# Two more query chunks of image 0 from raw weights, and image 1's first query chunk ahead of the last output tile

## What was changed

All 8 chunks of image 0 are made from raw weights, so the split query weights are wanted only in image 1, and their making is moved behind image 0's gram. Only the first two inverse columns are still picked by VectorE; the other six come from rows that ScalarE scales (`inverse_row`) and TensorE turns into columns by a matmul with a column of ones (`turn_inverse`), copied by ScalarE (`inverse_column`). The last quarter of the tokens is scaled on GpSimd (`last_scale`) and no longer on VectorE. `mean(n1, 0)` goes behind `k_tile(0, 0)`. In image 1 the first query chunk is issued before image 0's last output tile, and its softmax goes before the last residual.

```diff
...
     return slice(q * FT, q * FT + FT)
+
+
+def piece(t):
+    return min(t // 2, FIRST - 1)
+
+
+def of_piece(q):
+    return slice(2 * q, 2 * q + 2) if q < FIRST - 1 else slice(2 * q, CHUNKS)
...
+            def last_scale():
+
+                pool.wait_ge(inv_row_r, 2)
+                pool.wait_ge(n0.sq_added, 4)
+                pool.wait_ge(xs0, 3)
+                add(squares0[2][:, :, within(3)], xc[:, :, quarter(3)],
+                    r0[:, within(3)].unsqueeze(1).broadcast_to((P, J, FT)), ALU.mult).then_inc(xs0, 1)
+
             def weight_low(part, ks=range(2)):
                 col = slice(COLUMN[part], COLUMN[part] + C)
                 for k in ks:
                     pool.wait_ge(w_hi_r[part], 2 * k + 2)
-                    add(wq_lo[:, rows(k), col], scaled[part][:, rows(k), :], wq_hi[:, rows(k), col],
+                    add(wq_lo[:, rows(k), col], scaled(part, k), wq_hi[:, rows(k), col],
                         ALU.subtract).then_inc(w_lo_r[part], 1)
...
             first_low(1)
-            weight_low(Q_PART, (0,))
+            last_scale()
             first_low(2)
-            weight_low(Q_PART, (1,))
             first_low(3)
+            weight_low(K_PART)
             pool.wait_ge(x1_in, 16)
             channel_pair(n1, xb[:, 1, :, :], 0)
             channel_sum(n1, 0)
-            weight_low(K_PART)
             channel_pair(n1, xb[:, 1, :, :], 1)
...
                 k_low(0, j)
+            weight_low(Q_PART)
             for h in range(2):
...
                 copy(xn_hi[:, rows(c), :, :], chunks(squares0[min(c, 2)][:, :, within(c)])).then_inc(xhi0, 1)
+
+            def inverse_row(q):
+                act.wait_ge(n0.inv_dev, q + 1)
+                copy(first_guess_row(q)[0], var0[q], scale=-0.5 * X_SCALE).then_inc(inv_row_r, 1)
+
+            def inverse_column(q):
+
+                act.wait_ge(inv_turned, q)
+                ts = of_piece(q)
+                copy(inv_col[:, ts], nbank[:, 0:ts.stop - ts.start], scale=C / (P * X_SCALE)).then_inc(inv_col_r, 1)
...
                 by = un_scale(Q_PART)
-                if b == 0 and t < RAW:
-                    act.wait_ge(inv_col_r, t // 2 + 1)
+                if b == 0:
+                    act.wait_ge(inv_col_r, piece(t) + 1)
                     by = inv_col[:, t:t + 1]
...
             q_high(0, 1)
-            weight_high(Q_PART, (0,))
+            inverse_row(1)
+            inverse_column(1)
+            q_exps(0, 2)
             first_high(1)
-            q_exps(0, 2)
             first_guess(2)
             q_exps(0, 3)
             q_high(0, 2)
+            inverse_row(2)
             weight_bound(K_PART)
             first_high(2)
-            weight_high(Q_PART, (1,))
+            inverse_column(2)
             q_high(0, 3)
...
             act.wait_ge(w_lo_r[K_PART], 2)
-            square(n1, xc, sq_c1, 0)
             k_tile(0, 0)
             k_high(0, 0)
+            square(n1, xc, sq_c1, 0)
             gram_high(0)
+            weight_high(Q_PART)
             square(n1, xc, sq_c1, 1)
...
-            def first_inverse(q):
+            def first_inverse():
+                newton(n0, var0[0], 0, LN_C_EPS, first_guess_row(0))
+                dve.wait_ge(n0.inv_dev, 1)
+                picked = first_guess_row(0)[1].rearrange("p (k n) -> p k n", k=2)
+                stt(picked, var0[0].rearrange("p (k n) -> p k n", k=2), -0.5,
+                    ident[:, :].unsqueeze(1).broadcast_to((P, 2, P)), ALU.mult, ALU.mult).then_inc(on_diagonal, 1)
+                dve.wait_ge(on_diagonal, 1)
+                nc.vector.reduce_sum(inv_col[:, rows(0)], picked, AX.X).then_inc(inv_col_r, 1)
+
+            def late_newton(q):
                 newton(n0, var0[q], q, LN_C_EPS, first_guess_row(q))
-                dve.wait_ge(n0.inv_dev, q + 1)
-                picked = first_guess_row(q)[1][:, 0:FT].rearrange("p (k n) -> p k n", k=2)
-                stt(picked, var0[q][:, 0:FT].rearrange("p (k n) -> p k n", k=2), -0.5,
-                    ident[:, :].unsqueeze(1).broadcast_to((P, 2, P)), ALU.mult, ALU.mult).then_inc(on_diagonal, 1)
-                dve.wait_ge(on_diagonal, q + 1)
-                nc.vector.reduce_sum(inv_col[:, rows(q)], picked, AX.X).then_inc(inv_col_r, 1)
...
             q_normal(0, 1)
-            first_inverse(1)
+            late_newton(1)
+            q_shift_chunk(0, 2)
             first_scale(1)
-            q_shift_chunk(0, 2)
             q_low(0, 1)
             q_shift_chunk(0, 3)
             q_normal(0, 2)
-            first_inverse(2)
+            late_newton(2)
+            q_low(0, 2)
             first_scale(2)
-            q_low(0, 2)
             q_normal(0, 3)
             weight_diagonal(K_PART)
-            first_scale(3)
             q_shift_chunk(0, 4)
...
             q_low(0, CHUNKS - 1)
-            wait(dve, q_full, 0, RAW)
+            k_tile(0, 0)
+            wait(dve, q_full, 0, CHUNKS)
+            dve.wait_ge(xs0, 4)
             centre(n1, xb[:, 1, :, :], xc, nbank[:, :], 0)
-            k_tile(0, 0)
             gram_low(0)
...
             gather(3)
+            q_shift_chunk(1, 0)
+            q_normal(1, 0)
+            q_low(1, 0)
             residual(0, 3)
-            for t in range(CHUNKS):
+            for t in range(1, CHUNKS):
                 q_shift_chunk(1, t)
-                if t:
+                if t > 1:
                     q_low(1, t - 1)
...
                     wait(pe, eq_lo_r, b, t - DEPTH + 1)
-                elif b:
+                else:
                     wait(pe, x1_r, 0, 2)
                     if t == 1:
                         wait(pe, qv_r, 0, 2)
                         pe.wait_ge(xs1, 2)
-                if b == 0 and t % 2 == 0:
-                    pe.wait_ge(xlo0, t // 2 + 1)
-                if b == 0 and t == RAW:
+                if t == 0:
                     pe.wait_ge(w_hi_r[Q_PART], 4)
                     pe.wait_ge(w_lo_r[Q_PART], 2)
-                if b and t % 4 == 0:
+                if t % 4 == 0:
                     pe.wait_ge(xlo1, t // 4 + 1)
...
                     pe.wait_ge(n0.centred, q + 1)
+                    if q == 2:
+                        pe.wait_ge(inv_col_r, 2)
                     nc.tensor.matmul(var0[q], ones32, total0[:, 1, PART[q]], start=True, stop=True).then_inc(n0.var, 1)
+
+            def turn_inverse(q):
+
+                pe.wait_ge(inv_row_r, q)
+                if q == 1:
+                    pe.wait_ge(n0.centred, FIRST)
+                else:
+                    pe.wait_ge(xs0, 3)
+                ts = of_piece(q)
+                for k in range(ts.stop - ts.start):
+                    row = first_guess_row(q)[0][:, k * P:k * P + P]
+                    last = nc.tensor.matmul(nbank[:, k:k + 1], row, ones32[:, 0:1], start=True, stop=True)
+                last.then_inc(inv_turned, 1)
             def weight_spread(part):
                 pe.wait_ge(w_diag, part + 1)
                 if part == K_PART:
-                    pe.wait_ge(xs0, 4)
+                    pe.wait_ge(inv_col_r, FIRST)
                 if part == V_PART:
...
             raw_query(3, range(J))
+            turn_inverse(1)
             first_gram_chunk()
             raw_query(4, range(J))
             gram_chunk(0, 1)
+            turn_inverse(2)
             raw_query(5, range(J))
+            gram_chunk(0, 2)
             weight_spread(K_PART)
-            gram_chunk(0, 2)
+            raw_query(6, range(J))
+            gram_chunk(0, 3)
+            raw_query(7, range(J))
+            weight_spread(V_PART)
+            for t in (4, 5):
+                gram_chunk(0, t)
             for b in range(B):
-                for t in range(0 if b else RAW, CHUNKS):
-                    chunk(b, t)
-                    if b == 0 and t == 7:
-                        weight_spread(V_PART)
-                    if t >= 2:
-                        gram_chunk(b, t - (2 if b else 3))
-                    if b == 0:
-                        if t == 7:
-                            gram_chunk(b, 5)
-                            mean(n1, 0)
-                    else:
+                if b:
+                    for t in range(1, CHUNKS):
+                        chunk(b, t)
+                        if t >= 2:
+                            gram_chunk(b, t - 2)
                         if t in (2, 3):
                             mean(t0, t - 2)
                         if t == 7:
                             variance(t0, 0)
                 k_tile(b, 0)
+                if b == 0:
+                    mean(n1, 0)
                 for t in (6, 7):
...
                     else:
+                        if b == 0:
+                            chunk(1, 0)
                         wait(pe, x1_r, b, 1)
                     for p in range(PAIRS):
                         last = o_part(j, p)
...
```

More of the change, by code:

```diff
@@ L43 @@
 WARM_UP, WARM_MEAN = 11, 6
-RAW = 6
 XT_DEPTH = 4
@@ L177, in program @@
         k_gain = sb("k_gain", [P, PAIRS])
```

(19 more changed lines are left out.)

## The program it belongs to

```python
x = x + conv(ln_c(x))        # x: (16, 512, 1024) a core has 2 images
#   conv: q, k, v = w_qkv @ x           8 heads of 64 channels
#         k = softmax over the 1024 tokens; q = softmax over the 64 channels of a head
#         qv = q @ v.T ; out = qv @ k ; w_proj @ out + b_proj
t = tokens(x)
t = t + ffn(ln_t(t))         # Haar transform, interpolation, fc1 (2048), gelu, fc2, inverse Haar
```

## The kernel as it stood

| what | us |
|---|---|
| median of 3 runs | 311.66 (311.23 to 311.93) |
| the profiled execution's own time | 311.48 |
| its span, slowest core | 309.7 |
| TensorE matmul busy (share of the span) | 294.6 (95%) |
| VectorE busy | 221.3 (71%) |
| ScalarE busy | 173.0 (56%) |
| GpSimd busy | 170.6 (55%) |

### One profiled run, no edit

The page is one execution under the profiler, slowest core; times in us unless marked ns, Lnnn a source line. Parts: engine busy times, 40 slices in busy tenths (PEclk is TensorE's granted clock), DMA queues, the critical chain, the costliest instruction groups (busy, mean ns, idle before and its releaser), DMA issues.

```text
span 309.7 us, 3626 instructions; the slowest of 8 cores (306.6 to 309.7 us)
## 1 busy us (share of the span) xinstructions
PE 294.6 (95%) x1328; PEld 189.9 (61%) x1328; DVE 221.3 (71%) x294; ACT 173.0 (56%) x241; POOL 170.6 (55%) x91
## 2 busy tenths in 40 slices
PE   5999799999999999999999999999899999999990
PEld 5754334444646885444444646888688788888870
DVE  0389999954979895966769828996997499522243
ACT  1237888685857611455545445734889967444430
POOL 1155956999892644699853121468254908991000
PEclk9799999999999999999999999999999999999997
DMA  5931659581040439222100401900000000043007
GB/s 133 299 119 19 194 130 287 160 255 47 2 135 0 138 73 241 99 47 52 34 0 2 135 3 68 307 32 2 0 0 0 2 0 1 2 155 117 0 1 271
DMA packets 27138, 27.58 MB, mean 89 GB/s; under 512 B 18416, under 2 KB 19568, under 8 KB 26736
## 3 DMA queue, kind: packets, MB, share of 16 engines
q1 hardware_dynamic: 27120, 27.35, 30.9%
HBM read 18.96 MB, written 4.19 MB: 75 GB/s over the span
## 4 chain that ended last, share of the span: by engine, by line
PE 85%; DVE 7%; DMA 2%; ACT 2%; issue 1%; DVEq 1%
PE ring L110 21%; PE ring L112 21%; PE ring L111 21%; PE qv_bank L110 3%; PE qv_bank L112 3%; PE qv_bank L111 3%; DMA tokens<-in_x 2%; PE ring L1391 2%; PE ring L1523 2%; PE ring L1439 2%; DVE early L1019 1%; PE qv_bank L1391 1%; PE norm_bank L110 1%; PE norm_bank L112 1%; PE norm_bank L111 1%
## 5 line engine op out<-in xcount | busy, mean ns | idle before, releaser
L1159 DVE TENSOR_TENSOR h_lo<-ring,h_hi 128x512 fp32r<-128x512 f32 x32 | 21.9, 687 | 27.9 <-PE qv_bank L112 18.3
L813 ACT ACTIVATE ring<-ring,fc1b 128x512 f32<-128x512 f32 x32 | 21.1, 658 | 30.3 <-PE ring L112 30.3
L1082 DVE SCALAR_TENSOR_TENSOR w<-fc_staged,interp_taps,w 128x512 f32<-128x512 f32 x24 | 27.5, 1146 | 0.6
L110 PE MATMUL ring<-gq,xt_hi 128*128 128x512 f16 x64 | 24.3, 379 | 2.3 <-DMA xt_lo<-xn_lo 1.6
L500 POOL TENSOR_TENSOR ek_lo<-e_tmp,ek_hi 128x1024 fp32r<-128x1024 f32 x6 | 14.1, 2354 | 21.4 <-ACT ek_hi L649 21.4
L110 PE MATMUL ring<-ek_hi,mt 128*128 128x512 f32 x64 | 25.3, 395 | 0.0
L112 PE MATMUL ring<-ek_hi,mt 128*128 128x512 f32 x64 | 24.9, 389 | 0.0
L111 PE MATMUL ring<-ek_lo,mt 128*128 128x512 f32 x64 | 24.9, 389 | 0.0
L110 PE MATMUL ring<-ll_hi,w_hi 128*128 128x512 f32 x64 | 24.9, 389 | 0.0
L112 PE MATMUL ring<-ll_hi,w_lo 128*128 128x512 f32 x64 | 24.9, 389 | 0.0
L111 PE MATMUL ring<-ll_lo,w_hi 128*128 128x512 f32 x64 | 24.9, 389 | 0.0
(11 more groups left out here) (239 smaller groups left out, 813.6 us busy)
## 6 DMA issues: line engine op xcount, KB each, us to landing
fc_staged<-in_fc_rows SPq DMA_DIRECT2D x8, 1024.0 KB, 6.5
out_dram<-tokens SPq DMA_DIRECT2D x8, 512.0 KB, 3.8
tokens<-in_x SPq DMA_DIRECT2D x1, 2048.0 KB, 9.8
w<-in_fc_t SPq DMA_DIRECT2D x1, 2048.0 KB, 8.6
tokens<-in_x SPq DMA_DIRECT2D x2, 512.0 KB, 8.5
staged<-in_wqkv_t SPq DMA_DIRECT2D x2, 512.0 KB, 9.8
tokens<-in_x SPq DMA_DIRECT2D x1, 1024.0 KB, 11.3
staged<-in_wqkv_t SPq DMA_DIRECT2D x1, 1024.0 KB, 12.7
```

The costliest lines, as they stand in the source:

```text
L110: nc.tensor.matmul(out, a_hi, b_hi, start=start, stop=False, skip_group_check=skip)
L813: nc.scalar.activation(hbank[i % RING], hbank[i % RING], ACT.Gelu, bias=fc1b[:, g:g + 1]).then_inc(h_act.sem, 1)
L1082: stt(to, fc1_st[:, u % 2, i, :], coef[:, m, i:i + 1], to, ALU.mult, ALU.add).then_inc(tap, 1)
L1159: tt(h_lo[:, i % RING, :], hbank[i % RING], h_hi[:, i % RING, :].bitcast(F32), ALU.subtract).then_inc(h_lo_r.sem, 1)
```

## A guess before measuring

TensorE was taken to bound the kernel from image 0's first gram chunk on. Terms of +2.2 − 0.6 − 0.85 gave about +0.75 us, plus half of a new wait of up to 1 us: 312.8 us, range 311.0 to 314.2.

## Timing with the edit

Change in run time: +2.6%.

The changed kernel takes 319.59 us (319.22 to 319.98) against 311.55 us for the kernel before, timed beside it: 8.04 us more, a ratio of 1.0257 with a 95% interval of 1.0242 to 1.0273. The profiled core spans 318.2 us. TensorE is busy for 299.7 us instead of 294.6, so 5.1 us of the loss is busy time, some of it at half clock, and the rest is waiting.

The account below looks back on a forecast made before the run.

Parts of the forecast that it names:

- in image 1 the first gram chunk no longer waits for the first chunk's softmax: TensorE at image 1's first gram chunk: a wait of 0.69 us as listed, about 0.85 by the starts, goes.
- Two longer chunks: Image 0's gram on TensorE: two more chunks from raw instead of split weights add some 1.7 us.
- The turns: Small fp32 matmuls on TensorE in image 0: first falls into a wait that stays, second adds an estimated 0.5 us.
- Gaps that go: Image 0, before the key weights' spread and chunk 6: TensorE gaps of 0.24 and 0.20 us, up to 0.7, vanish.
- A new wait for the third key exponential: Before image 0's last key tile: low keys 2 to 3 us later make TensorE wait up to 1 us, half counted.
- The named way to the other side: Second turn hidden, gaps gone, no new wait, image 1 gains beyond its gap: 310.9 us; faster by over 0.2% given 0.24.

Follow-up runs that it names:

- image 0's part alone: The changed kernel with image 1's first query chunk, its softmax and the first channel sum's high half put back where they were: 315.34 us, ratio 1.0113.
- image 1's part alone: The kernel before with only image 1's first chunk ahead of image 0's last output tile, its softmax before the last residual, a channel-sum half later: 316.16 us.

## Review

### Why the prediction was wrong

Forecast were 312.8 us, in a range from 311.0 to 314.2; measured are 319.59, beside 311.55 for the kernel before. The direction was right, the size was not.

**The step that failed: "in image 1 the first gram chunk no longer waits for the first chunk's softmax", worth 0.85 us.** That wait did go. But the change puts the chunk's softmax ahead of the last residual of image 0 (which adds the attention's output to the tokens) in VectorE's order. The forecast put at nothing what this does to the residual, and to the channel sums that GpSimd makes from it and TensorE waits for.

The chunk's exponential stands on ScalarE behind a tap of fc1, a pass over a piece of fc1's weights that waits for its load. Counted from image 0's first residual, whose start TensorE sets, the exponential was ready at 16.3 us before the change, and the tap had started at 14.0 to 15.2 us, by core: it held nothing up. The change made the exponential ready at 12.5 us, but the load landed no earlier, and the tap started at 13.9 to 16.4 us. VectorE meanwhile stood still, for 5.21 us on the slowest core, with the residual behind it, and the residual started at 18.1 to 20.6 us instead of 12.2. TensorE then waited 2.6 to 3.0 us for the channel sums, on the slowest core also 2.0 us for the residual itself, and after that ran at half clock on seven of eight cores (0.50 of full speed, from 136 to 140 us of the trace, on the slowest).

The stretch from image 0's first residual to image 1's first key maximum, 55.98 us before, is 7.6 us longer on the slowest core: 1.3 us by the starts at the first gram matmul (2.1 us of new gap less the 0.85 us that went), 3.3 us of gap before the token mean, and 2.9 us of half clock (6.16 us from the mean to the next gram matmul instead of 3.26 us). On the median core it is 4.4 us longer.

This is the main cause. With the tap alone moved behind the chunk's first steps, the kernel took 315.03 us, and this stretch 56.2 us. With the residual alone moved ahead of the exponential's sum, the tap left in place, it took 314.98 us in one run, and 56.0 us on the median core. In the changed kernel it was 60.4 us, so undoing either link gives back 4.2 or 4.4 us of the 4.4 us lost. The Trainium skill, page "PSUM — Partial Sum Buffer", section "Engine vs sequencer instructions", says that the queues of ScalarE and VectorE are strictly first in, first out. The trace agrees: the residual needed nothing of the exponential and still waited for it.

The rest of the prediction was on image 0, where 2.1 us were forecast and 3.5 us measured, from its last centring to its first residual.

- **Two longer chunks, +1.7 us: right.** A raw chunk takes 3.43 us and a split one took 2.58.
- **The turns, +0.5 us: too low.** The first is hidden as forecast; the second, of four columns in eight records, took 0.81 us.
- **Gaps that go, −0.6 us: near.** At image 0's second key maximum the kernel after is 1.7 us behind. With 1.7 for the chunks and 0.8 for the turn, 0.8 us of gaps have gone.
- **A new wait for the third key exponential, up to 1 us and half of it counted: right in kind, too small.** It is 1.6 us. The forecast saw its cause in four passes of ScalarE over the query weights, put ahead of image 1's squares. With two of the four moved later the wait was 0.4 us, so these two make 1.2 of it. GpSimd's new order, with the key weights ahead of the channel sums, may add the rest; this was not tested alone.

With image 0's part alone the kernel took 315.34 us: that part by itself already lies above the forecast range. With image 1's part alone it took 316.16 us. **The named way to the other side,** an earlier first chunk that takes more off image 1 than its gap, did not come about: even with the tap out of the way the stretch took 56.2 us against 55.98, since a gap of 1.0 us before the mean came in for the 0.85 us that went.

### What to carry to other kernels

Before an instruction is put earlier in one engine's order, look at what stands ahead of its inputs on the engine that makes them: a wait for a load there, harmless so far, passes to all that is queued behind the consumer. Steps that other engines wait for (here the residual, for GpSimd's sums) go ahead of steps that only might be ready. Work is not free because it leaves the busiest place: of the query weights that were put off, one half came back as a wait of 1.2 us where it landed.

### What the runs showed of the hardware

- After a wait of TensorE the clock fell on most cores, not on all. After a wait of 2.8 us core 0 of the changed kernel was granted 0.61 of full speed from 132 to 136 us, and core 1, with waits of 0.7 and 3.0 us, stayed at 1.00. On the core with waits of 2.0 and 3.0 us the half clock cost 2.9 us; with image 1's part alone two cores with 1.7 or 1.8 and then 3.0 us lost nothing. Ten small matmuls in the wait kept the clock at 1.00 on all eight cores.
- A chunk in fp16 between two fp32 output tiles cost TensorE next to nothing by itself, though one step looks long: the first fp32 matmul behind it started 0.43 us before the next one (117.48 and 117.91 us on core 4), where they otherwise lie 0.23 us apart. But its record begins only 0.03 us behind the last fp16 one (117.45 us), so the two steps together took 0.46 us, as two usual ones do.
- Turning a row into a column by a matmul with one column of output took nearly as much time as a wide one: 0.10 us a record, 0.81 us for four tiles, on the engine that bounds the kernel. Two fp32 records of 128 columns took 0.22 us (47.88 to 48.10 us).
